# Decoder layer with 32 experts: down weights split once in the mixer, expert rows gated and written token by token, parts summed last

## Chip, cores and metric

The kernel runs on one core of a Trainium2 chip. The metric is the device time of one launch in microseconds. Engines: PE (TensorE), DVE (VectorE), ACT (ScalarE), POOL (GpSimd), and SP, which here only issues DMAs and waits.

## Reference

One decoder layer in float32, over x of [64, 128, 256] and a context of [64, 128, 192]:

```
xn = layernorm(x)*gamma + beta; k, v, r = xn@Wk.T, xn@Wv.T, xn@Wr.T
csum = cumsum(k*v*td**t, axis=1); wkv = tf*k*v + td*shifted(csum)
x = layernorm(x + (sigmoid(r)*wkv) @ Wo.T)                      # mixer
q, kk, vv = x@Wq, ctx@Wk, ctx@Wv                                # 8 heads of 64
x = layernorm(x + softmax(q@kk.T / 8) @ vv @ Wout + bout)       # cross attention
scores = l2norm(x) @ l2norm(centroids).T                        # 8 groups, 32 experts
top 4 groups, of their experts the top 4 per token; gates = softmax(top scores)
pos = place of the token in its expert's list; keep = pos < 1280
routed = sum over the 4 of gate*keep * (silu(x@wg_e) * (x@wu_e)) @ wd_e
x = layernorm(x + silu(x@sg) * (x@su) @ sd + routed)
```

The experts have 256 to 512 to 256 columns each.

## The kernel before

The program has four stages behind a short setup; each ends in a barrier. Tokens are handled in 16 groups of 512 (4 batches of 128). Exact float32 products by TensorE's fast form are made from split operands: `split_product` (L1280) multiplies high parts by high and low, and low by high, three matmuls for one. A high part is made by ACT (a copy that rounds), a low part by DVE or POOL (a subtraction).

**Mixer** (`mixer_stage`, L194). Sixteen periods, one a group. In a period PE turns, projects (`project`, L270) and mixes; ACT writes k, the sigmoid (`gate`, L337) and the transposed norm (`turned`, L324); POOL does `decayed` and `gated` (L390, L398); DVE the scan and moments. SP loads x rows and, at the end, the next stage's weights.

**Attention** (`attention_stage`, L555). Sixteen groups of four slots. `with_context` (L655) lists five products for the context's k and v, of which the last has 64 rows. The routing of a group runs one group behind: DVE chooses (L1091 to L1135) and places (`place`, L1137), POOL scatters token numbers to `slot_token` (`scatter`, L1006), 16 indirect DMAs a group, waits for them and then advances `tok` (L1027) for the next. DVE's slot step (L1154) waits for that update. SP fills `expert_rows` with zeros in between. Two rounds of the routing come after the last group, without PE's products.

**Expert** (`expert_stage`, L1291). Items of 256 rows of one expert, here 92, listed by a plan that SP, POOL, PE, ACT and DVE walk with a loop each. For item w SP issues `load_tok(w+2)`, `load_up(w+2)` (gate and up weights, 512 KB each), `load_down(w+1)` (512 KB) and `store(w-1)` (L1396 to L1401). POOL gathers the item's rows with two indirect DMAs (`gather`, L1428) and subtracts the low part of the down weights (`down_low`, L1438); ACT makes the high parts (L1527, L1536) and `hidden_high`; DVE the products, low parts and the copy out (`copied`, L1620). PE's order is up(w), turn(w+1), down(w-1) (L1512).

```
def item(w, a):
    load_tok(w + 2, a)
    load_up(w + 2, a)
    load_down(w + 1, 1 - a)
    if at_least(w, 1):
        store(w - 1, 1 - a)
```

**Combine** (`combine_stage`, L1646). Per group of 512 tokens: POOL fetches four expert rows a token with 16 indirect DMAs of 128 rows (`fetch`, L1710), PE computes the shared expert (`up`, `down`), DVE adds the four rows times their gates (`adds`, L1842), and the layer norm follows. PE's order is up(g), turn(g+1), down(g).

## Time and profile before

| | |
|---|---|
| time, median of 3 runs | 2382.77 us (2380.95 to 2389.75) |
| profiled execution: time, span | 2381.58 us, 2379.8 us |
| busy PE, DVE, ACT, POOL | 2077.2, 1609.6, 1244.8, 1374.9 us |
| DMA | 319.52 MB, 134 GB/s over the span |

The stages by time: setup to 12 us, mixer to 274, attention to 1006, its routing tail to 1112, expert to 1971.9, combine to 2379.8. Busy time is a sum over instructions of an engine and says nothing of who waits; idle time is listed per instruction with what ended it. `e_`, `a_`, `m_` and `f_` are the tiles of the expert, attention, mixer and combine stages. In timelines a row gives start, duration, engine, line, operation, and output<-inputs.

### The profile page before, as it was taken

How to read it: one execution, taken by the hardware profiler on the slowest of the kernel's cores; microseconds unless marked ns; L12 is line 12 of the kernel's file. 1: busy time of each engine (PE TensorE's matmuls, PEld its weight loads, DVE VectorE, ACT ScalarE, POOL GpSimd, SP SyncE). 2: the span in 40 equal slices, each digit the busy share in tenths (PEclk: the TensorE clock that was granted, in tenths of full speed). 3: DMA queues.
4: the chain of work that ended last, by engine and by line, in shares of the span. 5: the costliest groups of instructions: out<-in, count | busy, mean ns of one | idle time of the engine just before them, and what ended most of it. 6: DMA issues, size and time to landing. Idle time of an engine off the chain costs nothing. (4 is left out here: it accounts for less than half of the span.)

```text
span 2379.8 us, 52252 instructions
## 1 busy us (share of the span) xinstructions
PE 2077.2 (87%) x14104; PEld 1761.1 (74%) x14104; DVE 1609.6 (68%) x3990; ACT 1244.8 (52%) x3483; POOL 1374.9 (58%) x1664
## 2 busy tenths in 40 slices
PE   5999699999999999712999999999999956888794
PEld 3555467767777777612999999999999955777674
DVE  4666446677777777623777777777777743776766
ACT  2555355556556555402777777777777742222221
POOL 3666413467667666564555555555555535777775
PEclk9999799999999999955999999999999987999897
DMA  4200013323323323103666766666766744444443
GB/s 127 80 0 0 12 54 108 80 63 75 110 62 89 96 62 115 54 10 113 214 228 235 242 227 236 242 227 236 241 225 239 242 146 129 130 129 127 134 137 93
DMA packets 241877, 319.52 MB, mean 134 GB/s; under 512 B 38649, under 2 KB 162337, under 8 KB 241826
## 3 DMA queue, kind: packets, MB, share of 16 engines
q1 hardware_dynamic: 212322, 260.55, 33.2%
q0 software_dynamic: 29504, 58.37, 8.2%
q8 instruction: 22, 0.36, 0.1%
q14 instruction: 29, 0.24, 0.1%
HBM read 235.70 MB, written 83.14 MB: 134 GB/s over the span
## 5 line engine op out<-in xcount | busy, mean ns | idle before, releaser
L1434 POOL DMA_INDIRECT e_xg<-x_rows,e_tok x188 | 206.3, 1097 | 343.0 <-DMA e_tok<-slot_token 184.7
L1020 POOL DMA_INDIRECT slot_token<-tok,a_slot_i x256 | 266.5, 1041 | 189.1 <-issue 93.1
L1719 POOL DMA_INDIRECT f_row<-expert_rows,f_idx x256 | 265.6, 1038 | 90.3 <-issue 77.9
L1612 DVE TENSOR_TENSOR e_hid<-e_sg,e_u 128x256 f32<-128x256 f32 x368 | 155.0, 421 | 134.3 <-PE e_u L1287 105.9
L1562 ACT ACTIVATE e_sg<-e_g 128x256 f32<-128x256 f32 x368 | 141.7, 385 | 179.5 <-PE e_g L1287 179.2
L890 ACT ACTIVATE a_prob<-a_s,a_ntop 128x128 f32<-128x128 f32 x512 | 180.4, 388 | 1.6 <-DVE a_ntop L1225 0.3
L1810 ACT ACTIVATE f_sg<-f_g 128x512 f32<-128x512 f32 x64 | 38.3, 598 | 231.6 <-PE f_g L1287 228.1
L1443 POOL TENSOR_TENSOR e_wd1l<-e_raw_d,e_wd1h 128x256 fp32r<-128x256 f32 x184 | 130.4, 743 | 27.4 <-ACT e_wd1h L1541 27.1
L1443 POOL TENSOR_TENSOR e_wd0l<-e_raw_d,e_wd0h 128x256 fp32r<-128x256 f32 x184 | 131.0, 744 | 4.8 <-ACT e_wd0h L1541 3.9
L1287 PE MATMUL f_d<-f_wdh,f_hth 128*128 128x256 f32 x256 | 85.7, 335 | 54.0 <-DVE f_htl L1839 54.0
L802 PE MATMUL a_o<-a_wo,a_ot 128*128 128x256 f32 x512 | 126.0, 391 | 4.6 <-DVE a_ot L1255 4.6
L1287 PE MATMUL e_d<-e_wd1h,e_ht1h 128*128 128x256 f32 x368 | 108.3, 294 | 24.5 <-issue 24.5
L1625 DVE COPY e_out<-e_d 128x512 f32<-128x512 f32 x92 | 63.6, 691 | 88.0 <-PE e_d L1287 87.9
L890 ACT ACTIVATION_READ_ACCUMULATOR a_prob<-a_s,a_ntop 128x1 f32 x512 | 116.7, 228 | 0.0
L756 PE MATMUL a_a<-a_wv,a_ct 128*128 128x512 f32 (+1 forms) x320 | 104.0, 440 | 7.1 <-ACT a_rxt L875 5.7
L802 PEld LDWEIGHTS a_o<-a_wo,a_ot 128*128 128x128 f32 x512 | 95.6, 197 | 15.9 <-DVE a_ot L1255 4.8
L1287 PE MATMUL e_d<-e_wd0h,e_ht0h 128*128 128x256 f32 x368 | 107.1, 291 | 0.0
L1850 DVE SCALAR_TENSOR_TENSOR f_res<-f_row,gate,f_res 128x256 f32<-128x256 f32 x256 | 106.3, 476 | 0.1
L1287 PE MATMUL e_g<-e_xth,e_wg1h 128*128 128x256 f32 x368 | 103.5, 281 | 2.2 <-DVE e_xtl L1597 2.2
L1287 PE MATMUL e_g<-e_xth,e_wg0h 128*128 128x256 f32 x368 | 104.0, 283 | 1.1 <-DVE e_xtl L1597 1.1
L1287 PE MATMUL e_d<-e_wd1l,e_ht1h 128*128 128x256 f32 x368 | 104.4, 284 | 0.0
L1287 PE MATMUL e_d<-e_wd1h,e_ht1l 128*128 128x256 f32 x368 | 104.4, 284 | 0.0
(285 smaller groups left out, 7598.0 us busy)
## 6 DMA issues: line engine op xcount, KB each, us to landing
e_raw_g<-in_eg SPq DMA_DIRECT2D x94, 512.0 KB
e_raw_u<-in_eu SPq DMA_DIRECT2D x94, 512.0 KB, 4.3
e_raw_d<-in_ed SPq DMA_DIRECT2D x93, 512.0 KB, 5.2
expert_rows<-a_zero SPq DMA_DIRECT2D x16, 2560.0 KB
expert_rows<-e_out SPq DMA_DIRECT2D x92, 256.0 KB, 2.2
x<-in_x SPq DMA_DIRECT2D x16, 512.0 KB, 3.5
x_rows<-x SPq DMA_DIRECT2D x16, 512.0 KB
f_xs<-x_rows SPq DMA_DIRECT2D x16, 512.0 KB, 4.8
```

Source lines behind the costliest of these rows:

```text
L756: last = pe.matmul(out[:], token, weight, start=(n == 0), stop=(n == 4))
L802: last = pe.matmul(bank_o[:, 0:D], ot[:, m, :], wo[:, m, :], start=(m == 0), stop=(m == IC - 1))
L890: last = act.activation(prob[b % 2][:, h, :], bank_s[r][:, m * T:(m + 1) * T], ACT.Exp, bias=ntop[b % 2][:, h:h + 1], accum_out=den[b % 2] ...
L1020: pool.indirect_dma_start(k.slot_tok, bass.IndirectOffsetOnAxis(ap=slot_i[:, j, q:q + 1], axis=0), k.tok[:, j:j + 1], None, bounds_check=S ...
L1287: last = pe.matmul(out, a, b, start=(n == 0 and t == 0), stop=(n == len(chunks) - 1 and t == 2))
L1434: pool.indirect_dma_start(xg[a][:, n, :], None, k.x2_d, bass.IndirectOffsetOnAxis(ap=tok[a][:, n:n + 1], axis=0))\
L1443: pool.tensor_tensor(wd[par][1][:, m, :], raw_d[par][:, m, :], wd[par][0][:, m, :].bitcast(F32), ALU.subtract).then_inc(dl_rdy, 1)
L1562: act.activation(sg[m % 2][:], bank_g[m % 2][:, 0:SETW], ACT.Silu).then_inc(sg_rdy, 1)
L1612: dve.tensor_tensor(hid[m % 2][:], sg[m % 2][:], bank_u[m % 2][:, 0:SETW], ALU.mult)\
L1625: dve.tensor_copy(out[a][:, 2 * h:2 * h + 2, :], bank_d[a][0:RT, :].rearrange("p (t d) -> p t d", t=2)).then_inc(out_rdy, 1)
L1719: pool.indirect_dma_start(row[a][:, j, q, :], None, k.out_d[0:SLOTS, :], bass.IndirectOffsetOnAxis(ap=idx[a][:, j, q:q + 1], axis=0))\
L1850: dve.scalar_tensor_tensor(res[a][:, j, :], row[a][:, j, q, :], k.gate[:, bass.ds(g * TG * K + j * K + q, 1)], res[a][:, j, :], ALU.mult, ...
```

## The change

- Mixer: each period also loads two experts' down weights, ACT and POOL or DVE split them, and SP stores both parts (1 MB an expert) to a DRAM tensor `down_parts`. ACT's `down_high(g, 1)` stands ahead of `turned(g + 1)`.
- Attention: the fifth product of the context's k and v has 128 rows, the added ones zero. A scattered entry has three integers (token, destination, gate). The wait for POOL's update stands ahead of the gate step. Zeros go to `part_rows`, 2 MB a group.
- Expert: down weights come as parts, so ACT and POOL no longer split them. hid lies in PSUM. One bank each for turned rows and the down product. Rows are gated by DVE, which waits for the destinations' load, and stored by POOL with two indirect DMAs into `part_rows`, at 4 token + choice. SP loads the destinations of item w last in its item, after the stores of item w-2 have landed.
- Combine: the four rows a token lie side by side and are loaded by SP; POOL adds them (four 128x1024 additions a group). PE's order is up(g), turn(g+1), down(g-1).

The core of the diff:

```diff
@@ mixer_stage
+        down_raw = [p.sb(f"down_raw{i}", [P, HC, D]) for i in range(2)]
+        down = [p.sb(f"down{i}", [P, 2, HC, D], F32R) for i in range(2)]
...
+                def keep_down(g, i):
+                    sp.wait_ge(low_rdy[i], ONE + g + 1)
...
+                    sp.dma_start(parts[:, bass.ds(2 * g + i, 1), :],
+                                 down[i][:].bitcast(F32).rearrange("p h c n -> p (h c n)")[:, None, :]).then_inc(kept[i], 16)
...
+                with sp.Fori(0, NG - AHEAD) as g:
+                    for i in range(2):
+                        keep_down(g, i)
+                        load_down(g + 1, i)
+                    load_rows(g + AHEAD)
...
+                def down_high(g, i):
+                    act.wait_ge(raw_in[i], DMA + 16 * (g + 1))
+                    act.wait_ge(kept[i], DMA + 16 * g)
+                    act.activation(down[i][:, 0], down_raw[i][:], ACT.Copy).then_inc(high_rdy[i], 1)
...
+                    down_high(g, 0)
                     keys(g, 1)
                     if at_least(g, 2):
                         norm_out(g - 2)
                     gate(g, 1)
+                    down_high(g, 1)
                     if more(g):
                         turned(g + 1)
...
                     gated(g, 1)
+                    pool.wait_ge(high_rdy[0], ONE + g + 1)
+                    pool.tensor_tensor(down[0][:, 1], down_raw[0][:], down[0][:, 0].bitcast(F32), ALU.subtract)\
+                        .then_inc(low_rdy[0], 1)
...
                     summed(g, 1)
+                    dve.wait_ge(high_rdy[1], ONE + g + 1)
+                    dve.tensor_tensor(down[1][:, 1], down_raw[1][:], down[1][:, 0].bitcast(F32), ALU.subtract)\
+                       .then_inc(low_rdy[1], 1)
@@ attention_stage
-                    (weights[0:DH, 3, cols], ct[0:DH, 2, tokens])]
+                    (weights[:, 3, cols], ct[:, 2, tokens])]
...
-                    sp.dma_start(k.out_d[bass.ds(g * FILLED, FILLED), :].rearrange("(p n) d -> p n d", p=P),
-                                 zero[:, None, :].to_broadcast([P, FILLED // P, D])).then_inc(filled, 16)
+                    sp.dma_start(k.part_d[bass.ds(g * GW * K, GW * K), :].rearrange("(p n) d -> p n d", p=P),
+                                 zero[:, None, :].to_broadcast([P, GW * K // P, D])).then_inc(filled, 16)
...
-                                k.tok[:, j:j + 1], None, bounds_check=SLOTS - 1, oob_is_err=False)\
+                                entry[:, j, q, :], None, bounds_check=SLOTS - 1, oob_is_err=False)\
...
-                        pool.tensor_scalar(k.tok[:], k.tok[:], float(GW), None, ALU.add).then_inc(tok_rdy, 1)
+                        for n, step_by in enumerate((GW, GW * K)):
+                            last = pool.tensor_scalar(entry[:, :, :, n], entry[:, :, :, n], float(step_by), None, ALU.add)
+                        last.then_inc(tok_rdy, 1)
...
-                    then(dve.tensor_tensor(dif[:], ex[:], er[:, :, None].to_broadcast([P, TG, K]), ALU.mult))
+                    dve.wait_ge(tok_rdy, ONE + r)
+                    then(dve.tensor_tensor(entry_gate, ex[:], er[:, :, None].to_broadcast([P, TG, K]), ALU.mult))
...
-                    dve.wait_ge(tok_rdy, ONE + r)
                     dve.tensor_tensor(slot_i[:], far[:], base[:], ALU.add).then_inc(slot_rdy, 1)
@@ expert_stage
-        raw_d = [p.sb(f"raw_d{i}", [P, HC, D]) for i in range(2)]
-        tok = [p.sb(f"tok{i}", [RT, TI], I32) for i in range(2)]
-        hid = [p.sb(f"hid{i}", [P, SETW]) for i in range(2)]
+        wd_in = [p.sb(f"wd{i}", [P, 2, HC, D]) for i in range(2)]
+        tok = [p.sb(f"tok{i}", [RT, TI, 3], I32) for i in range(2)]
+        dest = [p.sb(f"dest{i}", [RT, TI, 3], I32) for i in range(2)]
+        bank_t, bank_d = p.bank("t"), p.bank("d")
+        bank_h = [p.bank(f"h{i}") for i in range(2)]
+        hid = [bank[:, 0:SETW] for bank in bank_h]
...
-                        sp.wait_ge(dl_rdy, ONE + HC * (w - 1))
-                    sp.dma_start(raw_d[a][:], one(down_d, e)).then_inc(d_in[a], 16)
+                        sp.wait_ge(d_done, ONE + NP * (w - 1))
+                    sp.dma_start(wd_in[a][:].rearrange("p h c n -> p (h c n)")[:, None, :],
+                                 down_d[:, bass.ds(e, 1), :]).then_inc(d_in[a], 16)
...
+                def load_dest(w, a, i):
                     start = slots(w)
+                    if at_least(i, 1):
+                        sp.wait_ge(put[a], 16 * TI * i)
+                        apart(sp, k.past_sp)
+                    sp.dma_start(dest[a][:], k.slot_tok[bass.ds(start, SETW), :].rearrange("(p n) a -> p n a", n=TI))\
+                        .then_inc(dest_in[a], 16)
...
+                def item(w, a, i):
                     load_tok(w + 2, a)
                     load_up(w + 2, a)
                     load_down(w + 1, 1 - a)
-                    if at_least(w, 1):
-                        store(w - 1, 1 - a)
+                    load_dest(w, a, i)
...
+                def put_rows(w, a):
+                    pool.wait_ge(out_rdy, OUT + TI * (w + 1))
+                    apart(pool, k.past_pool)
+                    for n in range(TI):
+                        pool.indirect_dma_start(k.part_d, bass.IndirectOffsetOnAxis(ap=dest[a][:, n, 1:2], axis=0),
+                                                out[a][:, n, :], None).then_inc(put[a], 16)
...
+                def item(w, a, i):
+                    gather(w + 2, a, i + 1)
                     if at_least(w, 2):
+                        put_rows(w - 2, a)
...
+                def gated(w, a, i):
+                    dve.wait_ge(dest_in[a], DMA + 16 * (i + 1))
...
+                        dve.tensor_scalar(out[a][:, n, :], bank_d[0:RT, (n % 2) * D:(n % 2 + 1) * D],
+                                          gate[:, n, 2:3], None, ALU.mult).then_inc(out_rdy, 1)
@@ combine_stage
+                def fetch_part(g, a):
+                    sp.dma_start(part[a][:].rearrange("p t q d -> p t (q d)"),
+                                 part_rows[:, bass.ds(g * TG, TG), :]).then_inc(part_in[a], 16)
...
+                    to = acc[a]
+                    for n, (out, x, y) in enumerate(((to, part[a][:, :, 0, :], part[a][:, :, 1, :]),
+                                                     (both, part[a][:, :, 2, :], part[a][:, :, 3, :]),
+                                                     (to, to[:], both[:]), (to, to[:], xs[a][:]))):
...
+                        pool.tensor_tensor(out[:], x, y, ALU.add).then_inc(acc_rdy, 1)
...
+                def group(g, a, i):
+                    up(g)
+                    if not is_last(g):
+                        turn(g + 1, 1 - a, i + a)
+                    if at_least(g, 1):
+                        down(g - 1, 1 - a)
```

SP in the expert stage's loop, one item, before (`e_tok` are the rows to gather, `expert_rows` the store):

```order
L1372 REGISTER_ALU [waits e_t_done]
L1372 DMA e_tok<-slot_token 128x2
...
L1379 ISA [waits e_wl]
L1379 DMA e_raw_g<-in_eg 128x2x512
...
L1382 DMA e_raw_u<-in_eu 128x2x512 [waits e_wl]
...
L1388 ISA [waits e_dl]
L1388 DMA e_raw_d<-in_ed 128x4x256
...
L1393 ISA [waits e_out]
L1393 DMA expert_rows<-e_out 128x512
```

And SP with the change:

```order
L1432 ISA [waits e_t_done]
L1432 DMA e_tok<-slot_token 128x6
...
L1439 ISA [waits e_wl]
L1439 DMA e_raw_g<-in_eg 128x2x512
...
L1442 DMA e_raw_u<-in_eu 128x2x512 [waits e_wl]
...
L1448 ISA [waits e_d_done]
L1448 DMA e_wd<-down_parts 128x2048
...
L1456 ISA [waits e_put0]
L1456 DMA e_dest<-slot_token 128x6
```

The store has left; in its place SP waits for POOL's stores (`e_put0`, `e_put1`) and loads `e_dest`. The tok load of the next item comes behind it.

POOL in the same loop, two items, before:

```order
L1431 ISA [waits e_t_done]
L1434 DMA e_xg<-x_rows,e_tok 128x256 [waits e_tok_in0]
L1434 DMA e_xg<-x_rows,e_tok 128x256
...
L1443 TENSOR_TENSOR e_wd0l<-e_raw_d,e_wd0h 128x256 [waits e_dh]
...
L1434 DMA e_xg<-x_rows,e_tok 128x256 [waits e_t_done,e_tok_in1]
L1434 DMA e_xg<-x_rows,e_tok 128x256
...
L1443 TENSOR_TENSOR e_wd1l<-e_raw_d,e_wd1h 128x256 [waits e_dh]
```

And POOL with the change:

```order
L1490 ISA [waits e_t_done]
L1493 DMA e_xg<-x_rows,e_tok 128x256 [waits e_tok_in0]
L1493 DMA e_xg<-x_rows,e_tok 128x256
...
L1501 DMA part_rows<-e_out,e_dest 41216x256 [waits e_out]
L1501 DMA part_rows<-e_out,e_dest 41216x256
...
L1493 DMA e_xg<-x_rows,e_tok 128x256 [waits e_t_done,e_tok_in1]
L1493 DMA e_xg<-x_rows,e_tok 128x256
...
L1501 DMA part_rows<-e_out,e_dest 41216x256 [waits e_out]
L1501 DMA part_rows<-e_out,e_dest 41216x256
```

The subtractions have left, and behind each pair of gathers stand two indirect stores of the item two back.

## Rows read from the trace of the kernel before

**Rows 1.** busy time by stage: PE, PEld, DVE, ACT, POOL (count); clock, DMA, GB/s
```profile
0.00:274.00 274.00, 240.02 (x770) 137.62 (x770) 164.20 (x400) 125.92 (x227) 157.32 (x208) 0.99 0.15 45
274.00:1006.00 732.00, 675.91 (x4607) 507.78 (x4608) 510.42 (x1420) 399.15 (x1423) 405.88 (x523) 0.98 0.28 80
...
1112.00:1939.00 827.00, 822.97 (x6972) 821.92 (x6972) 632.96 (x1381) 620.13 (x1659) 463.40 (x552) 0.99 0.68 234
...
1989.00:2380.00 391.00, 314.09 (x1656) 273.53 (x1656) 266.64 (x639) 89.46 (x158) 276.16 (x291) 0.89 0.41 123
```

**Rows 2.** mixer timeline: start, us, engine, line
```profile
154.80 0.60 ACT L341 ACTIVATE m_sr<-m_r 128x512 f32<-128x512 f32 x1 [0.33 <-PE m_r L281]
155.29 1.44 ACT L328 ACTIVATE m_xnt<-m_t,bet,gam 128x512 f32<-128x512 f32 x2
...
157.20 1.88 PE L281 MATMUL m_k<-m_xnt,m_wk 128*128 128x512 f32 x4
157.45 2.51 POOL L402 TENSOR_TENSOR m_y<-m_run,m_sr 128x512 f32<-128x512 f32 x2 [2.07 <-DVE m_run L458]
```

**Rows 3.** instructions of two lines, ns min/median/max
```profile
L1817 ACT ACTIVATE f_wgh<-f_raw_g x1: 1056/1056/1056, 1983.5 to 1983.5; 128x1024 fp32r<-128x1024 f32 x1
...
L952 POOL TENSOR_TENSOR x<-x,bout x16: 2362/2410/3309, 276.7 to 891.8; 128x1024 f32 x10, 128x1024 f32<-128x1024 f32 x6
```

**Rows 4.** busy time during the zero fill, columns as above
```profile
642.00:644.00 2.00, 2.00 (x21) 1.43 (x19) 1.13 (x3) 0.00 (x0) 1.87 (x2) 1.00 1.09 383
```

**Rows 5.** attention timeline; last, who waited for L1027 of POOL
```profile
611.55 1.62 PE L756 MATMUL a_a<-a_wv,a_ct 128*128 128x512 f32 x5
613.10 1.09 PE L795 MATMUL a_t<-ident,a_prob 128*128 128x128 f32 x8
...
612.68 0.18 PEld L756 LDWEIGHTS a_a<-a_wv,a_ct 64*128 64x128 f32 x1 [0.37 <-issue]
...
  DVE a_slot_i L1154: 11.6, 5
```

**Rows 6.** expert timeline, issues of SP and POOL
```profile
1501.72 0.37 SPq L1393 DMA_DIRECT2D expert_rows<-e_out  x1
1503.10 0.35 SPq L1372 DMA_DIRECT2D e_tok<-slot_token  x1
...
1505.59 0.96 POOL L1434 DMA_INDIRECT e_xg<-x_rows,e_tok  x1 [2.72 <-issue]
...
1510.65 0.37 SPq L1393 DMA_DIRECT2D expert_rows<-e_out  x1
1512.75 0.36 SPq L1372 DMA_DIRECT2D e_tok<-slot_token  x1
```

**Rows 7.** timeline of the routing tail, the last scatter and the update behind it
```profile
1038.31 0.97 POOL L1020 DMA_INDIRECT slot_token<-tok,a_slot_i  x1 [0.30 <-issue]
1040.60 0.24 POOL L1027 TENSOR_SCALAR tok<-tok 128x4 int32<-128x4 int32 x1 [1.32 <-DMA slot_token<-tok,a_slot_i]
```

**Rows 8.** expert stage DMA issues: count, KB, median us to landing
```profile
expert_rows<-e_out SPq DMA_DIRECT2D x90, 256.0 KB, 2.2
e_xg<-x_rows,e_tok POOLq DMA_INDIRECT x186, 4.8
```

**Rows 9.** combine: groups by line, two chain pieces, one timeline row
```profile
L1719 POOL DMA_INDIRECT f_row<-expert_rows,f_idx x244 | 253.0, 1037 | 86.1 <-issue 74.6 <-POOL f_idx L1713 11.5
L1850 DVE SCALAR_TENSOR_TENSOR f_res<-f_row,gate,f_res 128x256 f32<-128x256 f32 x256 | 106.3, 476 | 0.1
...
1993.78 1.40 PE f_g L1287 x6
...
2004.45 5.95 PE f_d L1287 x48
...
2371.63 1.40 DVE L1858 BATCH_NORM_STATS2 f_stat<-f_res 128x6 f32<-128x256 f32 x4
```

**Rows 10.** timeline at the attention's start, DVE
```profile
277.71 4.50 DVE L1174 TENSOR_TENSOR a_wk<-k,a_wk 128x512 fp32r<-128x512 f32 x2
```

More of the change, by code:

```diff
@@ L1545, in turned @@
                         act.wait_ge(u_done, ONE + HC * w)
[L1546 to L1548 removed]
+                    act.wait_ge(t_done, ONE + w + 1)
+                    act.activation(xt[0][:].rearrange("p c n -> p (c n)"), bank_t[:], ACT.Copy).then_inc(xh_rdy, 1)
                 def hidden_high(w, a, m):
@@ L1708, in _ @@
             def _(pool):
[L1709 to L1721 removed]
+                begin(pool, ve_rdy, rs_rdy, acc_rdy)
                 def rstd(g):
@@ new lines, in group @@
+                        if m == 0 and at_least(g, 2):
+                            moments(g - 2, a)
+                    hidden_low(g, a, HC - 1)
+                    if not is_last(g):
+                        turned(g + 1)
+                    if at_least(g, 1):
+                        summed(g - 1, 1 - a, i - 1 + a)
+                    if at_least(g, 2):
+                        normed(g - 2, a)
+                for c in range(DC):
+                    dve.wait_ge(xh_rdy, ONE + c + 1)
+                    dve.tensor_tensor(xt[1][:, c, :], bank_t[c][:], xt[0][:, c, :].bitcast(F32), ALU.subtract)\
+                       .then_inc(xl_rdy, 1)
```

471 lines of the change are left out of this document (226 added, 245 removed).

## The prediction

> **What bounds the kernel now.** I read the busy time by stage first [rows 1]. In the mixer TensorE (PE) works 240.0 of 274 us at clock 0.99, and after the first loads its periods stand back to back. The attention body has PE at 675.9 of 732 us. A routing tail without PE's products follows. The expert stage is full: 823.0 of 827 us, 92 items in 827 us or about 8.9 us an item (the gap between two output stores in [rows 6] is 8.93). In the combine stage PE has 314.1 of 391 us at clock 0.89. So PE sets the time in three stages, and the question in each is which loop outside PE stands close behind it. In the combine stage it stands in front: 244 row fetches of POOL take 253.0 us busy and 86.1 idle, 1.39 us each [rows 9], and sixteen of them per group make 22.2 us, near the stage's 23.4 us period (408 us from 1971.9 to the end, 16 groups, less the ends).
>
> **Mixer, down weights split once.** Each of 16 periods now loads two experts' down weights (1 MB), splits them and stores 2 MB. ACT gets two 128x1024 copies a period, 1.06 us each [rows 3]. The second stands between the m_sr activation and the transposed norm m_xnt of the next group. Now m_sr ends at 155.40, the two m_xnt take from 155.29 to 156.73, and m_k needs them at 157.20 [rows 2]: the slack is some 0.3 us, so at least 0.8 a period is added. A second loop is longer. POOL's subtract of expert 0 (2.41 us for 128x1024 [rows 3]) follows m_y, which ends at 159.96 [rows 2], so it is done at 162.4; then SP stores 1 MB, loads the next expert 0, stores the other MB and loads expert 1, which ACT must copy ahead of the next m_xnt, one period of 14.6 us (234 us of PE-bound time over 16) after 155.3. That leaves 169.9 + 0.3 - 1.1 - 162.4 = 6.7 us. The 2 MB of stores at 383 GB/s [rows 4] are 5.5, the 1 MB of loads at about 300 GB/s (between the expert stage's 234 [rows 1] and 383) 3.5, a landing 2.2 [rows 8]: 11.2. The chain comes back to POOL's subtract two periods later, so two periods share the 4.5 us too many: 2.2 a period, **+33 us** over 15. Bounds: +14 (0.94 a period, ACT alone) and +62 (15 us for 11.2). At the attention's start two memsets add 1.
>
> **Attention, padding and scatter.** A group of five matmuls, the last with 64 rows, takes 1.55 us (611.55 to 613.10), and its 64-row weight load stands idle 0.37 us first [rows 5]; five 512-column matmuls at the combine stage's spacing (1.40 us for six [rows 9]) take 1.17. That is 0.38 us for each of 128, 3.0 us of PE a group. I take all of it, as a fifth matmul of 128 rows has no such gap ahead of it. But POOL's routing loop stands close behind: DVE's slot step waited 11.6 us in 5 of 16 groups for its token update [rows 5], so that loop's round is near PE's period of 44.2 us (707 us over 16). The round gets 0.3 longer (a second update) and 1.3 (the wait for it now stands ahead of the gate, the 0.69 us position sum and three more steps), and 0.8 shorter where it waits for PE's products. I put it at 41.7 to 43.8, an estimate, against 41.2 for PE. So of 48 us I count **-30** (bounds -45 and -8). Two rounds of the tail have no PE to hide them; each gets 1.9 longer, **+4**.
>
> **Expert stage, the loop that decides.** The down split goes (ACT 4 copies, POOL 4 subtracts an item), the parts loaded are 1 MB for 0.5, so 2.5 MB an item; at 8.9 us that would be 0.86 of the engines' time, from 0.68 at 2 MB an item [rows 1], which would still fit. PE has the same matmuls. What is new is that an item ends in two indirect stores by POOL, queued behind the gathers of the item four later, and that SP's load of the destinations for item w waits for the stores of w-2 to land. SP stands in front of that wait with everything behind it, the next tok load first. The loop, once an item, is:
> - tok(w+2) issued to gather start: 2.49 us (1503.10 to 1505.59 [rows 6]); over five items 2.57.
> - gather, gather, put, put: three spacings. Fetches of 128 rows are 1.39 us apart [rows 9]: 4.2.
> - Second put issued to landed: a quiet scatter took 2.3 (1038.31 to 1040.60 [rows 7]), a 256 KB store 2.2, a gather in this stage 4.8 [rows 8]. A put has the software queue and the load of the one, the direction of the other; I take 3.3, nearer to the stores.
> - SP wakes: 0.25, an estimate from the 0.30 us of POOL between two issues [rows 7].
> - dest to tok(w+3): as store to tok now, 1.38 and 2.10 (1501.72 to 1503.10, 1510.65 to 1512.75 [rows 6]): 1.74.
>
> Together 12.1 us for 8.9, so 3.2 x 90 = **+288 us**. With the least of each it is 2.49 + 3.8 + 2.2 + 0.1 + 1.38 = 10.0 us (+99), with the gather's landing of 4.8 it is 13.6 (+423). PE idles 1.5 to 3 us an item; if it falls to its lower clock for a part, that costs nothing while its work stays under 12 us. The copies that leave ACT and POOL gain nothing, since PE has no idle between items now.
> The Trainium skill (DMA: Bandwidth & Descriptors, Anatomy of one DMA) gives 2.0 us plus bytes over 436 GB/s, 2.3 us for 128 KB, for a DMA from POOL. By that figure the loop would be 11.1 us and the whole 2498; the row of 4.8 us for a gather of that size speaks against it in this stage.
> At the start 0.5 MB more lies ahead of the first down: +2. At the end two gatings and two puts stand for a copy and a store: +2.
>
> **Combine.** POOL's 16 fetches a group go; SP reads 2 MB in rows of 4 KB. PE's group is then 8 x 1.40 + 1.1 (turn, as eight 128x128 matmuls [rows 5]) + 5.6 (the 5.95 [rows 9] less 0.3 of its start) = 17.9 us, 286 for 16, as down(g-1) stands behind up(g) and needs nothing fresh. The stage's first matmul starts at 1989.4 as now, the first group is some 1.3 us slower at the low clock, an estimate, and behind the last down come the sum (1.4) and what ran from 2371.63 to the end, 8.2 us [rows 9]: 1989.4 + 286 + 1.3 + 1.4 + 8.2 = 2286 for 2379.8, **-94 us** (bounds -100 and -70). POOL's four adds of 128x1024 are 4 x 2.41 = 9.6, with 1.6 of its other work 11.2 of 17.9; with its slow 3.31 us [rows 3] 14.8. DVE's 266.6 us [rows 1] lose the 106.3 of the gated adds [rows 9]: 10.0 a group.
> But at 277.71 two DVE subtracts of 128x512 took 4.50 us together [rows 10], beside POOL's one add of 3.31. If each of the four adds held DVE up for 3.31, DVE's group would be 10.0 + 13.2 = 23.3 us, 5.4 over PE's, and the stage -8 instead of -94: a rival below. The Trainium skill (SBUF — State Buffer, SBUF: two separate sides) has the two engines share a port pair as an exclusive lock, held for the whole instruction, when DVE's has two SBUF inputs; row and rule agree there.
>
> **Sum.** 2381.6 (span 2379.8 and what lies around it; 1.2 under the median of 2382.8) + 33 + 1 - 30 + 4 + 2 + 288 + 2 - 94 = **2588 us**, 8.6% slower.
>
> **Rivals.**
> - The loop does not bind, because SP and POOL get ahead of it. Then the expert stage stays at PE's 8.9 us and the result is 2588 - 288 = 2300, 3.4% faster. It ends on this side once the loop's round is under about 9.8 us (2381.6 + 90 x 0.9 - 82 = 2381). Against it: even the least of every term gives 10.0. For it: the order of SP's wait was read from the program, not seen in a trace, and the landing of a scatter in this stage is unseen. Chance 0.12.
> - The loop binds at 10.0 to 10.4 us: +99 to +135, so 2399 to 2435. It needs a quiet landing in a busy stage. Chance 0.10; a small error in one term takes its lower end within 0.5% of no change (12 us, about what a measurement of this kernel can tell), so 0.04 of it counts there.
> - The put lands as the gather does: 13.6 us a round, 2723. Chance 0.10.
> - DVE is held by POOL's adds in the combine stage: 2588 + 86 = 2674. Chance 0.10; against it, the median of POOL's 16 adds is 2.41 and 3.31 the largest [rows 3], and most of DVE's work there reads PSUM.
> - The forecast with the mixer at either bound and the attention at either bound: 2555 to 2640. Chance 0.58 for all of this.
>
> **Numbers.** Range 2435 to 2710: it leaves out the first rival and part of the two outermost, 2 in 10. If the first rival is left aside, 2480 to 2700 holds most. Faster by over 0.5%: 0.11, the first rival less 0.01 for its slow end. Within: 0.05, that and the 0.04 above. Slower: 0.84, the rest.
>
> **What would show it.** In the changed trace: SP's dest load some 8 to 10 us behind its own tok load, with the put as what it waited for, and the tok load right behind it; POOL's puts 4.2 us after the gather; PE idle ahead of the turn of each item, released by x (the gather); an item period of 12.1 us. In the mixer a period of 16.8 for 14.6, with ACT's copy waiting for down_raw. In the attention no idle ahead of the fifth weight load, and DVE's gate step waiting for tok. In the combine stage 17.9 us a group with PE over 95% busy. Items at 8.9 us with SP waiting for t_done would make the forecast wrong, as would a combine stage over 330 us.

## The result, and the profile after

The changed kernel takes 2687.4 us (median of 8 runs, 2678.2 to 2698.0), the one before 2384.3 us (8 runs). The ratio is 1.127 with a 95% interval of 1.125 to 1.130. The forecast was 2588 us with a range of 2435 to 2710: the direction and the decisive loop were right, 99 us were missing.

The busy time by stage of the changed kernel, cut at its own boundaries (columns as in [rows 1]; mixer, attention, expert, combine):

```profile
0.00:330.00 330.00, 259.03 (x770) 142.25 (x770) 194.49 (x416) 154.15 (x259) 210.59 (x223) 0.94 0.55 190
330.00:1041.00 711.00, 646.31 (x4616) 518.75 (x4616) 512.54 (x1380) 400.18 (x1423) 420.62 (x541) 0.97 0.23 71
1137.00:2374.00 1237.00, 957.92 (x6996) 931.91 (x6996) 647.54 (x1385) 489.58 (x1202) 375.33 (x372) 0.89 0.56 198
2374.00:2687.00 313.00, 286.78 (x1664) 253.55 (x1664) 215.16 (x387) 92.10 (x163) 190.77 (x96) 0.95 0.46 166
```

In the expert stage PE is busy 958 of 1237 us, where it was 823 of 827. No engine and no transfer fills the stage: POOL is busy for 30% of it, DMA for 56% at 198 GB/s, less than the 234 GB/s of before. In the combine stage PE is busy for 287 of 313 us.

For the ledger a stage is taken from one mark to the next: POOL's memset of the zero tile (start of the attention stage), SP's first load of `e_tok`, SP's first load of `f_xs`, the end of the span. Every number is the start of one timeline row, or a difference of two.

| stage | before | after | difference | forecast |
|---|---|---|---|---|
| mixer (with setup) | 274.4 | 330.2 | +55.8 | +33 |
| attention and its tail | 828.1 | 806.3 | -21.8 | -25 (1 - 30 + 4) |
| expert | 869.4 | 1237.8 | +368.4 | +292 (2 + 288 + 2) |
| combine | 407.9 | 312.5 | -95.4 | -94 |
| span | 2379.8 | 2686.8 | +307.0 | +206 |

**Expert stage.** SP's issues and then POOL's in one item (timeline: start, duration, engine, line, operation, output<-inputs):

```profile
1499.97 0.34 SPq L1432 DMA_DIRECT2D e_tok<-slot_token  x1
1501.36 0.40 SPq L1439 DMA_DIRECT2D e_raw_g<-in_eg  x1
1501.85 0.42 SPq L1442 DMA_DIRECT2D e_raw_u<-in_eu  x1
1503.23 0.35 SPq L1448 DMA_DIRECT2D e_wd<-down_parts  x1
1511.38 0.35 SPq L1456 DMA_DIRECT2D e_dest<-slot_token  x1
1513.23 0.34 SPq L1432 DMA_DIRECT2D e_tok<-slot_token  x1
...
1502.35 0.98 POOL L1493 DMA_INDIRECT e_xg<-x_rows,e_tok  x1 [8.58 <-issue]
1503.63 0.96 POOL L1493 DMA_INDIRECT e_xg<-x_rows,e_tok  x1 [0.30 <-issue]
1504.90 1.01 POOL L1501 DMA_INDIRECT part_rows<-e_out,e_dest  x1 [0.30 <-issue]
1506.22 0.99 POOL L1501 DMA_INDIRECT part_rows<-e_out,e_dest  x1 [0.30 <-issue]
```

This is the loop of the forecast: tok at 1499.97, gather at 1502.35, second store at 1506.22, dest at 1511.38, next tok at 1513.23, 13.3 us. An item took 8.9 us from store to store in [rows 6]; now 8.2 us pass between the issue of the down load and that of dest alone. The list of SP's waits names what it stood for (total us, times, longest), and the DMA issues of 1200 to 2380 us give the landing of the stores (count, median us to landing):

```profile
SPq L60 <- DMA part_rows<-e_out,e_dest: 630.1, 90, 8.6
```

```profile
part_rows<-e_out,e_dest POOLq DMA_INDIRECT x180, 4.9
```

PE, the limit before, now waits for the gathered rows: the view of one line's waits (L1538, the turn) has

```profile
  DMA e_xg<-x_rows,e_tok: 543.2, 177
```

This counts PE and its weight load together, so about 270 us of idle PE. The PE clock of the stage is 0.89 for 0.99.

**Mixer.** One period, by engine: SP's stores and loads, ACT's copy of the first expert's weights with its wait, and what leads from it to the subtraction for which SP waits:

```profile
156.97 0.37 SPq L262 DMA_DIRECT2D down_parts<-m_down  x1
157.55 0.38 SPq L256 DMA_DIRECT2D m_down_raw<-in_ed  x1
...
175.01 0.37 SPq L262 DMA_DIRECT2D down_parts<-m_down  x1
...
163.42 1.06 ACT L390 ACTIVATE m_down<-m_down_raw 128x1024 fp32r<-128x1024 f32 x1 [2.36 <-DMA m_down_raw<-in_ed]
164.38 0.58 ACT L372 ACTIVATE m_kc<-m_k 128x512 f32<-128x512 f32 x1
...
164.99 0.69 DVE L495 TENSOR_TENSOR m_kv<-m_kc,m_v 128x512 f32<-128x512 f32 x1 [2.32 <-ACT m_kc L372]
167.14 2.27 DVE L501 TENSOR_TENSOR_SCAN m_run<-keep,wkv_in 128x512 f32<-128x512 f32 x1 [1.46 <-POOL wkv_in L438]
...
170.28 2.19 POOL L446 TENSOR_TENSOR m_y<-m_run,m_sr 128x512 f32<-128x512 f32 x1 [1.94 <-DVE m_run L505]
172.43 2.35 POOL L458 TENSOR_TENSOR m_down<-m_down_raw,m_down 128x1024 fp32r<-128x1024 f32 x1
```

The period is 18.0 us (156.97 to 175.01), for 14.6 before. The weights of the first expert are issued at 157.55 and land at 163.42; ACT's queue stands still for them, m_kc behind it starts 5.7 us after PE starts its m_k (158.72 to 164.38), for 2.0 in the kernel before (149.45 to 151.45). Through DVE's product, POOL's decay, DVE's scan and POOL's gating it comes to the subtraction after which SP may load again.

**Combine.** The chain that ended last is PE's products nearly throughout, in groups of 17.5 us (2420.30 to 2437.84 from down to down), where before it was mostly POOL's row fetches [rows 9]:

```profile
2420.30 5.75 PE f_d L1346 x48
2426.05 1.39 PE f_g L1346 x6
...
2437.84 5.75 PE f_d L1346 x48
```

### The profile page after: what moved, and what is told of

Read it like the earlier page. It is cut to its first block and busy times, and to the rows that moved or that the text cites. A ratio compares the mean times of both kernels' runs of the same rounds, so it can differ in the third digit from the quotient of the medians.

```text
span 2686.8 us, 50594 instructions
## 1 busy us (share of the span) xinstructions
PE 2163.5 (81%) x14104; PEld 1857.4 (69%) x14104; DVE 1596.0 (59%) x3703; ACT 1139.0 (42%) x3054; POOL 1252.1 (47%) x1307
## 5 line engine op out<-in xcount | busy, mean ns | idle before, releaser
L1083 POOL DMA_INDIRECT slot_token<-a_entry,a_slot_i x256 | 274.1, 1071 | 175.2 <-issue 85.5
L1538 PE MATMUL e_t<-ident,e_xg 128*128 128x128 f32 x372 | 73.3, 329 | 262.5 <-DMA e_xg<-x_rows,e_tok 262.5
L1538 PEld LDWEIGHTS e_t<-ident,e_xg 128*128 128x128 f32 x372 | 46.8, 161 | 280.7 <-DMA e_xg<-x_rows,e_tok 280.7
L1682 DVE TENSOR_SCALAR e_out<-e_d,e_dest 128x256 f32<-128x256 f32 x184 | 80.7, 480 | 251.8 <-PE e_d L1346 251.8
L1501 POOL DMA_INDIRECT part_rows<-e_out,e_dest x184 | 192.5, 1046 | 78.5 <-issue 69.1
L1667 DVE TENSOR_TENSOR e_h<-e_sg,e_u 128x256 f32<-128x256 f32 x368 | 157.4, 428 | 83.4 <-PE e_u L1346 31.2
L1346 PE MATMUL e_d<-e_wd,e_ht1h 128*128 128x256 f32 x736 | 181.5, 347 | 23.5 <-issue 23.5
L1346 PE MATMUL e_d<-e_wd,e_ht0h 128*128 128x256 f32 x736 | 175.4, 339 | 0.0
L1346 PEld LDWEIGHTS e_d<-e_wd,e_ht1h 128*128 128x128 f32 x736 | 152.0, 252 | 23.7 <-issue 23.7
L1346 PEld LDWEIGHTS e_d<-e_wd,e_ht0h 128*128 128x128 f32 x736 | 146.3, 243 | 0.0
L1346 PE MATMUL e_d<-e_wd,e_ht1l 128*128 128x256 f32 x368 | 124.0, 337 | 0.0
L1346 PE MATMUL e_d<-e_wd,e_ht0l 128*128 128x256 f32 x368 | 121.5, 330 | 0.0
```

Of the source, the lines that this page charges most:

```text
L1083: pool.indirect_dma_start(k.slot_tok, bass.IndirectOffsetOnAxis(ap=slot_i[:, j, q:q + 1], axis=0), entry[:, j, q, :], None, bounds_check=S ...
L1346: last = pe.matmul(out, a, b, start=(n == 0 and t == 0), stop=(n == len(chunks) - 1 and t == 2))
L1501: pool.indirect_dma_start(k.part_d, bass.IndirectOffsetOnAxis(ap=dest[a][:, n, 1:2], axis=0), out[a][:, n, :], None).then_inc(put[a], 16)
L1538: last = pe.transpose(bank_t[:, c * SETW + n * RT:c * SETW + (n + 1) * RT], xg[a][:, n, c * P:(c + 1) * P], k.ident[0:RT, 0:RT])
L1667: dve.tensor_tensor(hid[m % 2], sg[m % 2][:], bank_u[m % 2][:, 0:SETW], ALU.mult)\
L1682: dve.tensor_scalar(out[a][:, n, :], bank_d[0:RT, (n % 2) * D:(n % 2 + 1) * D], gate[:, n, 2:3], None, ALU.mult).then_inc(out_rdy, 1)
```

## The experiments

Each run is compared with the kernel before on the same chip. That kernel took 2390 to 2397 us in these comparisons and 2384 in the one above, so differences to the changed kernel's 2687 below some 12 us are not read. A stage whose code is the same varies less: the changed mixer has 327.9 to 330.2 us in six traces. Stage times are from the marks of the ledger, in us:

| run | time | ratio to before | mixer | attention | expert | combine |
|---|---|---|---|---|---|---|
| changed kernel | 2687.4 | 1.127 | 330.2 | 806.3 | 1237.8 | 312.5 |
| dest one item later | 2348.1 | 0.980 (0.978 to 0.981) | 328.8 | 805.9 | 899.7 | 313.0 |
| stores ahead of gathers | 2342.8 | 0.978 (0.976 to 0.981) | 329.0 | 804.5 | 890.6 | 312.8 |
| POOL held, one memset | 2680.0 | 1.119 (1.117 to 1.121) | 327.9 | 804.1 | 1232.4 | 312.4 |
| POOL held, four memsets | 2857.9 | 1.192 (1.187 to 1.198) | 330.2 | 804.6 | 1408.0 | 313.7 |
| down load behind dest | 2770.8 | 1.156 (1.151 to 1.161) | 329.6 | 804.5 | 1320.6 | 314.2 |
| second copy behind norm | 2691.2 | 1.123 (1.121 to 1.125) | 327.8 | 806.8 | 1241.2 | 315.0 |
| both copies behind norm | 2678.0 | 1.117 (1.113 to 1.121) | 321.8 | 805.7 | 1241.8 | 314.2 |
| mixer subtraction ahead | 2634.8 | 1.102 (1.100 to 1.105) | 318.3 | 804.0 | 1198.1 | 313.2 |
| mixer subtraction and stores ahead | 2334.1 | 0.976 (0.973 to 0.978) | 317.4 | 806.4 | 895.0 | 314.6 |
| dest later, split in expert stage | 2276.0 | 0.949 (0.946 to 0.953) | 275.7 | 807.1 | 880.9 | 313.9 |
| the same, stores ahead | 2278.7 | 0.954 (0.952 to 0.955) | 274.9 | 804.1 | 880.7 | 313.4 |
| before with padding alone | 2375.6 | 0.994 (0.992 to 0.996) | 275.3 | 813.9 | 870.7 | 415.5 |

### The loop opened on SP's side

```diff
                 def item(w, a, i):
                     load_tok(w + 2, a)
                     load_up(w + 2, a)
+                    if at_least(w, 1):
+                        load_dest(w - 1, 1 - a, i - 1 + a)
                     load_down(w + 1, 1 - a)
-                    load_dest(w, a, i)
```

(and the last destinations loaded behind the loop; SP runs its first four items outside its loop.)

> The changed kernel with one thing moved: SP loads the destinations of item w-1 (not w) in its item w, ahead of the down load. Loop theory: the wait for the two stores then has an item of slack, the loop tok, gather, put, dest spans two items (13 us over 2), and the expert stage falls back to PE's 8.9 us an item: 1237.8 - 92 x 4.1 = about 865 us, the whole 2687 - 372 = about 2315 us. Rival, transfers: the items are 13.0 us long since 2.5 MB and a gather landing of some 5 us stand in each; then the time stays within 40 us of 2687. Between, 2330 to 2450, the loop was one of two limits that stand close together.

Measured 2348.1 us, 0.980 of the kernel before. The expert stage fell by 338 us, from 1237.8 to 899.7. The loop theory holds; transfers did not set the 13 us, since the same bytes now go in 9.3 us an item (from tok to tok over 90 items; 9.0 in the kernel before). The time is 33 us over the number expected, and the stage 30 over the 869.4 us of before. The expectation had called a time in 2330 to 2450 the sign of a second limit close behind the loop. It is PE, which is busy for 819 of 830 us of this stage (1160 to 1990 us). The stores landed no sooner than in the changed kernel (DMA issues, 1200 to 1960 us):

```profile
part_rows<-e_out,e_dest POOLq DMA_INDIRECT x165, 5.2
```

So it was not the landing's length that went away, but its place in the round.

### The loop opened on POOL's side

```diff
                 def item(w, a, i):
-                    gather(w + 2, a, i + 1)
                     if at_least(w, 2):
                         put_rows(w - 2, a)
+                    gather(w + 2, a, i + 1)
```

> The changed kernel with POOL's order turned: the two stores of item w-2 ahead of the two gathers of item w+2; SP's order as in the changed kernel. Loop theory: the stores no longer hang on SP's tok load, so the round put, landing, dest, tok no longer closes through POOL within the item, and an item falls from 13.0 to 8.9 to 10 us: 2310 to 2420 us. Rival, transfers: no change, 2687 within 40 us. Rival, landing alone: if it is only the 5 us of the stores' landing in front of SP, whatever the order, then an item stays over 12 us and the time over 2590.

Measured 2342.8 us, with SP's order untouched. In this run the stores also landed sooner (DMA issues, 1200 to 1960 us):

```profile
part_rows<-e_out,e_dest POOLq DMA_INDIRECT x167, 3.7
```

The third theory, landing alone whatever the order, expected over 2590 us and falls. With the run before, whose landings stayed at 5.2 us, it follows that the time was lost because a landing of 5 us stood in one round with the tok load, the gathers and their order on POOL.

### Delays in the loop

```diff
                     gather(w + 2, a, i + 1)
                     if at_least(w, 2):
+                        pool.memset(spare[:], 0.0).then_inc(spared, 1)
+                        pool.wait_ge(spared, w - 1)
                         put_rows(w - 2, a)
```

> The changed kernel with a memset of 128x1024 and a wait for it on POOL between the gathers and the stores of each item, 1.0 to 1.5 us more in the supposed loop. Loop theory: each item is longer by the whole of it, 90 x (1.0 to 1.5) = 90 to 135 us, so 2777 to 2822 us. Rival, transfers or PE as the limit: POOL is busy under 5 us of an item's 13, the memset is hidden, and the time stays within 20 us of 2687.

Measured 2680.0 us: no change, as the rival said, though the loop was shown by the two runs above. The round, taken apart into four terms over the items of a run (means in us, worked out from the timeline's rows of SP and POOL), shows why:

```
                          tok to    first gather to  second store  dest    item
                          gather    second store     to dest       to tok
changed kernel             2.45      3.94             5.08          1.56    13.02
one memset                 2.45      5.72             3.23          1.56    12.97
four memsets               2.46      8.28             2.66          1.56    14.97
down load behind dest      4.33      4.23             2.73          2.71    14.00
mixer subtraction ahead    2.41      3.94             4.66          1.57    12.57
```

The memset put 1.78 us between gather and store, and the landing behind it shrank by 1.85. A store's landing is therefore not a fixed time: it ends at about the same moment whether the store is issued at 6.4 or at 8.2 us after tok. The next run took the delay further.

```diff
-                        pool.memset(spare[:], 0.0).then_inc(spared, 1)
-                        pool.wait_ge(spared, w - 1)
+                        for n in range(4):
+                            pool.memset(spare[:, 1024 * n:1024 * (n + 1)], 0.0).then_inc(spared, 1)
+                        pool.wait_ge(spared, (w - 1) * 4)
```

> The changed kernel with four memsets of 128x1024 on POOL between the gathers and the stores of an item, 4.5 to 5 us where the run before had one. That run added 1.8 us between gather and second store, and the wait from there to SP's next issue fell by the same 1.85 (from 5.1 to 3.2 us). Loop theory with loads in it: the stores land when the loads that SP issued ahead of them (2 MB) have, but never under some 2.7 us after their issue; so the first 2.3 us of a delay are hidden and the rest lengthens each item: (4.5 to 5.5) - 2.3 = 2.2 to 3.2 us, +200 to +290 us, 2885 to 2975 us. Rival, the loop never was the limit but the 13 us of transfers: POOL's busy time stays under 10 us of 13, and the time stays within 40 us of 2687.

Measured 2857.9 us. The gap between gather and store grew by 4.34 us, the landing fell by 2.42 to 2.66, and 1.95 us an item came through. In one item of this run the second store starts at 1525.45 and SP issues dest at 1528.11:

```profile
1525.45 0.99 POOL L1502 DMA_INDIRECT part_rows<-e_out,e_dest  x1 [0.30 <-PE e_t L1542]
```

```profile
1528.11 0.35 SPq L1457 DMA_DIRECT2D e_dest<-slot_token  x1
```

From the second store to dest it never took under 2.64 us in this run. The result lies 27 us under the range expected, since the delay itself was 4.3 us and not 4.5 to 5.5. With the 4.34 us that were measured and the 2.3 that the expectation took as hidden, its rule gives 2.0 us an item, for 1.95 measured.

### What the landing waits for

```diff
                     load_up(w + 2, a)
-                    load_down(w + 1, 1 - a)
                     load_dest(w, a, i)
+                    load_down(w + 1, 1 - a)
```

> The changed kernel with the 1 MB down load behind the destinations' load in SP's item instead of ahead of it, so that 1 MB instead of 2 is in flight when the stores are issued. Theory, the stores' landing waits for the loads: from the second store's issue to the dest issue 2.7 to 3.5 us instead of 5.1, and dest to tok 1.2 us longer; an item 11.5 to 12.6 us, 2560 to 2650 us. Rival, 5 us is the latency of such a store in itself: landing stays at 5.1, an item 14.2 us by the later tok load, 2790 us.

The landing fell from 5.08 to 2.73 us, so 5 us is not the latency of such a store in itself. By itself this does not show that the down load had held the stores: the second one was also issued later, 8.6 us after tok for 6.4, and the memset run, at 8.2 us, already had 3.23 with the loads in their old order. The landings themselves show it. In the changed kernel (DMA issues, 1200 to 2380 us) the down load has

```profile
e_wd<-down_parts SPq DMA_DIRECT2D x88, 1024.0 KB, 7.1
```

In the item shown above it was issued at 1503.23 and landed at 1510.3; the second store, issued at 1506.22, landed at 1511.1. Over 89 items of that trace the store lands 0.7 us behind the down load on average, and the two moments move together (correlation 0.98). With none of SP's loads outstanding the store is quick: in this run the gate and up loads had landed 6.3 us after tok, ahead of both stores, and with four memsets the second store was issued at 10.7, behind the down load's landing at 10.2. The DMA issues (1200 to 2300 us) of this run, then of the four memsets:

```profile
part_rows<-e_out,e_dest POOLq DMA_INDIRECT x158, 2.5
```

```profile
part_rows<-e_out,e_dest POOLq DMA_INDIRECT x146, 2.4
```

The time did not fall. It rose to 2770.8 us, near the 2790 of the rival, whose reason (a landing of 5.1) is refuted. The order moved the load in front of the tok load, which then took 1.9 us longer to bring POOL to its gather, and SP's step from dest to tok grew by 1.15; 0.29 came from the gathers. An item is 13.02 - 2.35 + 1.88 + 1.15 + 0.29 = 13.99 us, as measured. The expectation counted the 1.2 but not that tok, 3 KB, would land late behind the down weights. The mechanism of the landing is settled, the number expected was wrong by 120 us and more.

### The mixer

ACT's second copy moved behind the norm, as the first step of the forecast's mixer term would have it:

```diff
                     gate(g, 1)
-                    down_high(g, 1)
                     if more(g):
                         turned(g + 1)
+                    down_high(g, 1)
```

> The changed kernel with ACT's second copy of a period, down_high(g, 1), behind turned(g + 1) instead of ahead of it. The mixer now has periods of about 18.0 us for 14.6 before. Theory, the copy's place and its wait for the loaded weights hold the transposed norm: the copy's deadline moves by most of a period, and the mixer falls by 30 to 50 us: 2637 to 2657 us. Rival, POOL and DVE work (the subtractions) stretch the period: the gain is under 15 us. Rival, the stores' landing moved onto the copy that comes first in the next period: the gain is 15 to 30 us.

No gain in time (2691.2 us); the mixer's 327.8 us are what the unchanged mixer had in another run (327.9). The second copy is not in the limiting loop. The trace of this run has the first copy waiting as before, 2.36 us, and a period of 18.0 us (154.95 to 172.98). So the first copy was moved too:

```diff
-                    down_high(g, 0)
                     keys(g, 1)
...
                     gate(g, 1)
-                    down_high(g, 1)
                     if more(g):
                         turned(g + 1)
+                    down_high(g, 0)
+                    down_high(g, 1)
```

> The changed kernel with both of ACT's copies of a period (down_high of 0 and 1) behind turned(g + 1). In the changed kernel the first copy waits 2 us for its weights with the k copy (m_kc) behind it, and that one leads through DVE and POOL to the subtraction that SP's next load of those weights waits for, one period of 18.0 us. Theory, this loop through the first copy sets the period: with the copy out of m_kc's way it falls to 14.6 to 15.5 us, and the time by 35 to 52 us to 2635 to 2652. Rival, the SP side sets it (3.5 MB of transfers per period): no more than 10 us are gained.

The mixer fell by 8.4 us and the time by 9, which is the rival's number. Most of the 8.4 come from the first two periods and the last (15.5, 14.9 and 16.3 us); all between take 18.2. The rival's reason is not in the trace: ACT's copies wait for no transfer there, and the period is 18.2 us for another reason. Timeline of that run, DVE and POOL:

```profile
166.49 3.08 DVE L527 TENSOR_TENSOR m_down<-m_down_raw,m_down 128x1024 fp32r<-128x1024 f32 x1 [2.67 <-ACT m_down L390]
169.49 0.68 DVE L510 TENSOR_TENSOR x<-m_o,x 128x512 f32 x1
...
166.14 2.34 POOL L458 TENSOR_TENSOR m_down<-m_down_raw,m_down 128x1024 fp32r<-128x1024 f32 x1
172.01 0.23 POOL L421 TENSOR_SCALAR m_ve<-m_mv 128x4 f32<-128x4 f32 x1 [3.53 <-DVE m_mv L479]
```

DVE now waits 2.67 us for the late copy. Its subtraction, beside POOL's, takes 3.08 us where it mostly took 1.22 in the changed kernel, and the residual, the moments and POOL's root behind them come late to the next norm. By these rows a loop was exchanged for one of the same length, and this run does not decide between the theories. The next one opens the first loop without touching ACT:

```diff
                     decayed(g, 1)
+                    pool.wait_ge(high_rdy[0], ONE + g + 1)
+                    pool.tensor_tensor(down[0][:, 1], down_raw[0][:], down[0][:, 0].bitcast(F32), ALU.subtract)\
+                        .then_inc(low_rdy[0], 1)
                     gated(g, 0)
                     gated(g, 1)
-                    pool.wait_ge(high_rdy[0], ONE + g + 1)
-                    pool.tensor_tensor(down[0][:, 1], down_raw[0][:], down[0][:, 0].bitcast(F32), ALU.subtract)\
-                        .then_inc(low_rdy[0], 1)
```

> The changed kernel with POOL's subtraction of the first expert (low0) ahead of its two gating products (m_y) instead of behind them; ACT's order as in the changed kernel. Theory, one loop within a period: low0 ends, SP stores and loads the next weights (5.9 us to landing), ACT copies, then m_kc, DVE's m_kv, POOL's wkv_in, DVE's scan and run, POOL's m_y and low0 again, 18.0 us. With low0 ahead of the gating the loop is low0, load, copy, m_kc, m_kv, wkv_in, low0: 2.4 + 0.8 + 5.9 + 1.1 + 0.6 + 0.7 + 1.3 + gaps = 13 to 14 us, under PE's 14.6, so a period becomes 14.6 to 16 us and the mixer 30 to 50 us shorter: 2637 to 2657 us. Rival, the gating set back by 2.4 us holds PE's m_o and gives it all back: within 12 us of 2687. Rival, the transfers themselves (3.5 MB a period) hold 18 us: no change either, but with SP waiting for no POOL subtraction.

Measured 2634.8 us, 2 us under the range expected, but the time came from two places. The mixer fell by 11.9 us, where 30 to 50 were expected. Every second of its periods takes 16.5 us, the others but the first 16.8 to 19.8, and the mean is 17.3 for an expected 14.6 to 16. One of 16.5:

```profile
158.90 0.37 SPq L262 DMA_DIRECT2D down_parts<-m_down  x1
...
175.43 0.37 SPq L262 DMA_DIRECT2D down_parts<-m_down  x1
```

ACT's first copy does not wait in it any more. The loop through it was real, but others stand within 2 us of it. The other 39.7 us came in the expert stage, whose code is the same: the landing term of its round was 4.66 us instead of 5.08, 0.42 us in each of 90 items, and the down load, behind which the stores land, came in 10.0 us after tok instead of 10.5. A rival to the mixer's order as the cause is the chip. This run was made on the chip of the padding run below, where the unchanged down load of the expert stage landed in a median of 5.0 us for 5.2 in the trace of the kernel before; and of the two runs that split in the expert stage, the one on this chip has 3.4 us for the other's 3.7. The changed kernel was not run beside it. Whether the 40 us add to the gain of an open loop was the question of the next run, on another chip, which has both of POOL's orders turned:

> The changed kernel with both orders of POOL turned: in the expert stage the stores ahead of the gathers (2343 us by itself), in the mixer the subtraction ahead of the gating. The latter took 52 us off the changed kernel, but by its trace only 12 of them in the mixer (330.2 to 318.3 us, a period 16.5 us for 18.0) and 40 in the expert stage, whose code is the same. If those 40 us belong to the loop of the expert stage, they are not to be had twice: 2343 - 12 = 2331 us. Rival, the 40 us come from the mixer's change in some other way and add up: 2291 us. In either case slower than the kernel that splits in the expert stage, 2276 us, if splitting once in the mixer does not pay.

Measured 2334.1 us, 3 from the 2331 of the first theory: the mixer kept its 12 us, the expert stage (895.0 for 890.6) gained nothing. The 40 us do not add up. Since this run has another chip and no shorter landing than its partner (3.8 for 3.7 us), it does not decide whether they came from the chip or from the mixer's order; that stays open.

### Does splitting once pay

The mixer of the kernel before, and the down weights loaded whole (512 KB) and split by ACT and POOL in the expert stage as before, all else as in the run with dest one item later (of the expert stage's edit, SP's load and POOL's part):

```diff
-                    sp.dma_start(wd_in[a][:].rearrange("p h c n -> p (h c n)")[:, None, :],
-                                 down_d[:, bass.ds(e, 1), :]).then_inc(d_in[a], 16)
+                    sp.dma_start(raw_d[a][:], one(down_d, e)).then_inc(d_in[a], 16)
...
                     if at_least(w, 2):
                         put_rows(w - 2, a)
+                    down_low(w, a)
```

> The kernel of the first run (destinations one item later) with the mixer of the kernel before, and the down weights loaded whole and split in the expert stage as before (ACT copies, POOL subtracts behind its stores). Theory: splitting once in the mixer costs its 56 us there and buys nothing while PE is the limit of the expert stage: 2348 - 56 = 2292 us. Rival, POOL becomes the limit: two gathers, two stores and four subtractions are 4 x 1.3 + 4 x 0.74 = 8.2 us of an item's 9.1, and waits between them make an item 9.5 to 10.5: 2330 to 2420 us.

Measured 2276.0 us, 0.949 of the kernel before (interval 0.946 to 0.953): the fastest of the study, faster than both kernels of the case. That is 16 us under the 2292 expected: the mixer took 275.7 us again, as expected, and the expert stage fell by a further 19 us to 880.9, which was not expected and was not taken apart. Its busy row, 1120 to 1960 us:

```profile
1120.00:1960.00 840.00, 809.02 (x6823) 808.53 (x6821) 619.14 (x1347) 584.83 (x1522) 680.06 (x722) 0.98 0.69 224
```

POOL is busy for 680 of 840 us and still is not the limit; PE is, with 809. So splitting the down weights once costs 53 us in the mixer and lengthens the expert stage by 19 instead of shortening it, 72 us in all (2348.1 to 2276.0). What makes this kernel faster than the one before is not in the expert stage, which has 11.5 us more than before. It is the combine stage (-94.0) and the attention (-21.0). With the stores ahead of the gathers as well:

> The fastest kernel so far (destinations one item later, mixer of before, down split in the expert stage: 2276 us) with POOL's stores ahead of its gathers in an item as well. Theory: PE is busy 809 of 840 us there, and no transfer is waited for, so POOL's order hardly matters: within 8 us of 2276. Rival, stores that wait for DVE's gating hold back the gather and the four subtractions behind them: 10 to 60 us slower.

Measured 2278.7 us and 880.7 in the expert stage: POOL's order does not matter once the loop is open, as the theory said.

### The padding alone

```diff
-                    (weights[0:DH, 3, cols], ct[0:DH, 2, tokens])]
+                    (weights[:, 3, cols], ct[:, 2, tokens])]
```

(with two memsets of the added weight rows, and their count in the waits.)

> The kernel before with the fifth product of the context's k and v padded to 128 rows, and nothing else. The changed kernel's attention stage, from its first zero fill to the first load of the expert stage, was 806.3 us for 828.1. Theory as forecast: the padding gains up to 48 us on PE and the routing with three-integer entries and an earlier wait gives some back; then the padding alone gains more than the 22 us seen: 25 to 45 us of 2383. Rival, the routing loop of POOL limits the stage already before its change: 15 to 25 us. Rival, the gap ahead of the 64-row load is not from its 64 rows: under 5 us.

Measured 2375.6 us, ratio 0.994 (0.992 to 0.996), so some 14 us gained (10 to 19); the attention stage has 813.9 us for 828.1. The forecast's theory, padding gains more than the 22 us seen and the new routing gives some back, is refuted: the padding gives some 14. The other 7.6 us (813.9 to 806.3) would be the changed routing's, with its zero fill of 2 MB for 2.5, but that gain is not shown: the combine stage, the same in both kernels, also differs by 7.6 us between the traces of this run and of the kernel before. PE lost work, 29.2 us of the attention's (675.9 to 646.7), and then waited. Waits of PE's turn for the softmax in 400 to 1000 us, of the kernel before, then of this run:

```profile
PE a_t L795 <- DVE a_prob L1236: 23.8, 29, 2.4
```

```profile
PE a_t L795 <- DVE a_prob L1237: 38.8, 33, 3.2
```

So 15 us of what was taken off PE there became idle time, spent waiting for DVE's shares of the softmax.

## Why the prediction was right or wrong

- **What bounds the stages**: right. Before, PE bounded mixer, attention and expert stage and POOL's fetches the combine stage.
- **The loop that decides, its members and their order**: right, term by term. The first run that opened it took 338 us out of the stage. Tok to gather was put at 2.57 us and measured 2.45; three spacings 4.2 and 3.94; dest to tok 1.74 and 1.56.
- **Second put issued to landed**: the step that failed. It was taken at 3.3 us (and 0.25 for SP to wake), "nearer to the stores"; measured 5.08 for both together. That is 1.5 us too little, of which the other three terms gave back 0.6 by being too large: 0.9 us an item, and with it the stage's 76 (368 for 292) of the 99 us missing. The row of [rows 8] for a gather in this stage, 4.8 us, was the better measure, and it was left as a bound. The reason given, that a put has the direction of a store, does not bear: with none of SP's loads outstanding the term was 2.7 us, near the quiet scatter's 2.3 [rows 7], and in the changed kernel the store came in 0.7 us behind the 1 MB down load. The estimate of 2.3 us that the sentence on the Trainium skill's formula (DMA: Bandwidth & Descriptors, Anatomy of one DMA) gave is near that floor of 2.64 to 2.73, which has SP's waking in it; it is not what a loaded queue shows.
- **Rivals**: a loop that does not bind was given 0.12 and fell with the first trace. The one with a put landing as a gather does, 13.6 us and 2723, had 0.10 and came nearest in its mechanism: 13.0 us and 2687. The 2674 of DVE held in the combine stage is nearer as a number only; that stage came out as forecast.
- **PE's idling**: right in kind. It waits for the gathered rows, at a clock of 0.89.
- **Mixer**: too small, and the loop was the wrong one. The forecast took the second copy and the second expert's weights, a chain that comes round in two periods. The first run on the mixer showed the second copy to be free. It is the first copy, with m_kc behind it in ACT's queue, which leads back to POOL's subtraction within one period: 18.0 us for 14.6, where 16.8 were forecast. Turning POOL's order took 12 us out; the other 44 of the 56 were not taken apart. One further loop of nearly the same length was seen (DVE's subtraction beside POOL's, with both copies moved).
- **Attention**: -21.8 for -25, by luck of two errors. The padding was put at 48 us of PE work, of which 18 would be given back by routing. It took 29 us of work off PE and gave 14 in time, since PE then waits longer for DVE's softmax; the routing, forecast as a loss, gave none back. PE's saving was priced without asking what is late next on DVE.
- **Combine**: -95.4 for -94. The group was put at 17.9 us and measured 17.5, and the rival in which POOL's adds hold DVE up did not occur at a cost: POOL's adds took 2.5 to 2.8 us in the median, and PE was busy for 287 of 313 us.

## What to carry to other kernels

When a change puts a queue's wait for a landing between two loads, write down the round that closes through it and sum it once per item; it can be far longer than any engine's work and shows in no busy time. Price the landing in it from a transfer of the same queue in the same stage, under the same load, and look for the order that gives the wait an item of slack: moving one call here was worth 338 us. In the tightly packed mixer both steps moved off the supposed loop uncovered another nearly as long. A preparation step is worth moving only if its old place was on the limit, which the down split was not.

## What the runs showed of the hardware

- A small indirect store (128 KB) lands late when a large load of another queue, issued ahead of it, is still outstanding: a median of 4.9 us in the changed kernel, the second store 0.7 us behind the landing of the 1 MB down load, against 2.4 to 2.5 us in the two runs where that load had landed, or nearly, or was not yet issued. Delaying its issue by 1.8 us left the moment of its landing in place.
- A 3 KB load was held up too: tok to gather went from 2.45 to 4.33 us when 1 MB was issued just ahead of it.
- A DVE subtraction of 128x1024 took 3.08 us beside one of POOL's of 2.34 that had started 0.35 us earlier, and ended 1.1 us behind POOL's; mostly it took 1.22 in the changed kernel's order. [rows 10] showed the same at the attention's start. The Trainium skill (SBUF — State Buffer, SBUF: two separate sides) describes the two engines' shared ports as an exclusive lock; these durations agree.
